# A fused text, state-space and product-key kernel: the dense head's weights as a stage of the next turn, three folded weight pairs, and a backward state sum on VectorE

### What does this kernel compute?

```python
h = concat(tok(x), txt(x_txt))                    # text: fast memory, layernorm, 4 MLP layers
h = h + attn(layernorm(h))                        # two mamba scans, forward and flipped
h = h + ffn(layernorm(h))                         # product-key attention

# attn, per direction: 128 channels, 16 states
xi, z = split(x @ W_in); xi = silu(conv4(xi) + conv_b)
dt, Bm, Cm = split(xi @ W_x); dt = softplus(dt @ W_dt + b_dt)
h_t = exp(dt * A) * h_(t-1) + dt * Bm * xi        # h0 = 0
y = (sum over n of h_t[n] * Cm[n]) + xi * D; out = (y * silu(z)) @ W_out
# attn = concat(out_fwd, flip(out_bwd)) @ merge_W

# ffn, 8 heads, 2 x 64 keys, 64 * 64 table rows a head
sim = einsum(q_pk(x @ Wq_pk), pk_keys)            # (2, T, 8, 64)
top 16 of each half -> 256 sums -> top 16 -> softmax weights and row numbers
k, v = weighted sums of 16 rows of keys_table and values_table
out = causal_softmax(q k^T) v @ Wo
```

### What was edited?

A sixth stage, dense (D), is added. It holds the work on the dense head that the key stage did at its end, and runs in the turn after, on image b, while M and K work on b+1. It uses only the two row banks: each of 16 units has two blocks of 128 rows (before, each of 8 units had four blocks in a pair of banks). The first mean of M no longer waits for the dense weights; the first row broadcast does. On chip, once, three pairs of weights are multiplied: Wq_pk with pk_keys, W_out with merge_W, W_x's first 16 columns with W_dt. The scores go straight into the row banks, and VectorE reads them there. The backward states are summed by a reduction on VectorE, the forward states still by 16 products with the identity. The dense head's exponentials (e01) come later in the key stage and use a small copy of its own scores. The order of the turn is new.

```diff
-TURN = """T M T M T T M M H H T H T M T M H H M T M A M T A T A M A M M M T T M M L L T K K L K K K K L T L K K
-          L K L L K L K T L K T L K K T L K K K"""
+TURN = """M T D M D T M D H D M T D H D D M T D H D T H D D A M T A M M A T M M A T M T M M T M M
+          L L T K K L K K K T K L L K K L T K L L K L K T L K T L K K T L K T K K T"""
...
+                running["D"] = dense(*this)
...
 # VectorE, mix
+                    if r == 1:
+                        v.wait_ge(*mix_v.at(b, "c_b3"))
+                        v.tensor_reduce(y_b, state[:, 1, :, :].rearrange("p n t -> p t n"), AX.X,
+                                        ALU.add).then_inc(*mix_v.of("y_b"))
...
 # VectorE, keys
-                v.wait_ge(*key_a.at(b, "sims"))
-                v.nop(nofuse=True)
-                for q, h in groups:
-                    ins = v.max(topv[:, q, h, 0:8], sims[:, q * H + h, :])
+                for q in range(2):
+                    v.wait_ge(*key_p.at(b, f"sims{q}"))
+                    v.nop(nofuse=True)
+                    ins = v.tensor_copy(own_sims[:, q, :], sims[q][:, RH, :])
...
+                    for h in range(H):
+                        ins = v.max(topv[:, q, h, 0:8], sims[q][:, h, :])
...
 # VectorE, dense: e1n, the four e_parts, same_rank and counts come over from keys, then
+                for u in range(UNITS):
+                    both = row_bank[u % 2][:, 0:2 * UNIT * T].rearrange("p (s n t) -> p s n t", s=2, n=UNIT)
+                    part = dense_w[:, UNIT * u:UNIT * u + UNIT, :]
+                    v.wait_ge(*den_p.at(b, f"unit{u}"))
+                    v.scalar_tensor_tensor(out=part, in0=both[:, 0], scalar=float(TOP),
+                                           in1=e1T[:, :].unsqueeze(1).to_broadcast([128, UNIT, T]),
+                                           op0=ALU.is_gt, op1=ALU.mult).then_inc(*den_v.of(f"e1_{u}"))
+                    v.wait_ge(*den_v.at(b, f"e1_{u}"))
+                    v.tensor_tensor(part, part, both[:, 1], ALU.mult).then_inc(*den_v.of(f"w{u}"))
+                    if u % 2 == 1:
+                        yield
...
 # TensorE, mix
-                    t.wait_ge(*den_v.at(b - 1, f"w{NB // 4 - 1}"))
+                    t.wait_ge(*key_v.at(b - 1, "spread"))
                 mean("", hT[:, :], mix_a.at(b, "stream"))
...
-                    t.wait_ge(*key_a.at(b - 1, "sims"))
+                    t.wait_ge(*den_v.at(b - 1, f"w{UNITS - 1}"))
                 row_group(0)
...
+                t.wait_ge(*mix_v.at(b, "c_f3"))
+                sum_states(0)
                 row_group(14)
+                sum_states(1)
                 row_group(15)
-                sum_states(0)
-                sum_states(1).then_inc(*mix_p.of("y"))
+                sum_states(2)
+                sum_states(3).then_inc(*mix_p.of("y"))
...
-                    ins = mm(mix_bank[0:64, r * T:(r + 1) * T], w_out[:, r, :], yv[:, r, :])
-                ins.then_inc(*mix_p.of("o"))
-                t.wait_ge(*mix_a.at(b, "o"))
-                t.nop(nofuse=True)
-                for r in range(2):
-                    ins = mm(mix_bank[0:64, 256:256 + T], merge[:, r, :], oT[:, r, :], r == 0, r == 1)
+                    ins = mm(mix_bank[0:64, 256:256 + T], w_out[:, r, :], yf[:, r, :], r == 0, r == 1)
...
-                    ins = mm(wide_bank[:, c * T:(c + 1) * T], wq_pk[:, c, :], n2T[:, :])
-                ins.then_inc(*key_p.of("q"))
-                yield
-                t.wait_ge(*key_a.at(b, "q"))
-                for c in range(4):
                     o = 256 * (c % 2)
-                    ins = mm(row_bank[c // 2][0:T, o:o + 256], qp[:, c, :], pk_keys[:, c, :])
-                ins.then_inc(*key_p.of("sims"))
+                    ins = mm(row_bank[c // 2][0:T, o:o + 256], n2T[:, :], wqk[:, c, :])
+                    if c % 2 == 1:
+                        ins.then_inc(*key_p.of(f"sims{c // 2}"))
...
 # TensorE, dense
+                for u in range(UNITS):
+                    if u >= 2:
+                        t.wait_ge(*den_v.at(b, f"w{u - 2}"))
                     t.nop(nofuse=True)
+                    both = row_bank[u % 2]
+                    for n in range(UNIT):
+                        m = UNIT * u + n
                         i = 2 * m % (NK // 2)
+                        mm(both[:, n * T:(n + 1) * T], pick_key[:, m, :], countsT[:, :])
+                        ins = mm(both[:, (UNIT + n) * T:(UNIT + n + 1) * T],
+                                 pick_row[:, i:i + 2, :].rearrange("p i j -> p (i j)"), partsT[:, 2 * m // (NK // 2), :])
+                    ins.then_inc(*den_p.of(f"unit{u}"))
+                    if u % 2 == 1:
+                        yield
```

More of the change, by code:

```diff
@@ L42 @@
 NB = NK * NK // 128
+UNIT = 2
+UNITS = NB // UNIT
 TILES = [t for t in range(T) if t % LEND != LEND - 1]
@@ L244, in fused_embed_kernel @@
         counts = sb("counts", [T, 2, NK])
+        e_rest = counts[:, 0, :].rearrange("t (g k) -> t g k", g=2)
         ident_bf = sb("ident_bf", [128, 128], BF16)
@@ L276, in fused_embed_kernel @@
         dense_sum = head_bank[1][:, 392:392 + T]
+        sims = [row_bank[q][0:T, :].rearrange("t (h k) -> t h k", h=H) for q in range(2)]
+        wqk = W('pk_keys')[0:E, :].rearrange("p (c n) -> p c n", c=4)
+        spare_w = dense_w[:, :, :].rearrange("p m t -> p (m t)")
+        wq_turned = spare_w[:, 0:4 * E].rearrange("p (c e) -> p c e", c=4)
+        out_turned = spare_w[0:E, 256:256 + 2 * DM].rearrange("p (r n) -> p r n", r=2)
+        x_turned = spare_w[0:RK, 512:512 + 2 * DM].rearrange("p (r n) -> p r n", r=2)
         rmax = head_bank[1][0:T, 496:496 + H]
@@ L314, in fused_embed_kernel @@
[L314 to L320, removed]
+                       + ["y", "merged", "mean2", "var2"])
@@ new lines, in fused_embed_kernel @@
+        key_p = signal("key_p", ["sims0", "sims1", "heads", "lend", "rows_turn", "wts_turn"])
+        key_a = signal("key_a", ["heads", "wexp", "lend"])
+        den_v = signal("den_v", ["own_sims", "top_less", "e1n", "hi", "rest", "mid", "last", "lo", "same_rank", "count",
+                                 "same_key", "ranked", "counts"]
+                       + [f"{s}{u}" for u in range(UNITS) for s in ("e1_", "w")])
+        den_a = signal("den_a", ["e01", "turned"])
+        den_p = signal("den_p", ["turned"] + [f"unit{u}" for u in range(UNITS)] + ["sum"])
@@ L333, in turn @@
         def turn(stages, n, i):
-            text, mix, keys, sums_low, sums_high, attend = stages
+            text, mix, keys, dense, sums_low, sums_high, attend = stages
             p = n % 2 if isinstance(n, int) else n.parity
@@ L814, in attend @@
                 yield
-            schedule(v, text, mix, keys, sums_low, sums_high, attend)
+            schedule(v, text, mix, keys, dense, sums_low, sums_high, attend)
         @block.scalar
@@ L845, in mix_stats, with keep_turned, keep_folded @@
                       mix_v.at(b, f"center{i}"), mix_p.at(b, f"var{i}"), (f"square{i}", f"log{i}", f"rstd{i}"))
+            def keep_turned():
+                a.wait_ge(fold_p, 1)
+                a.activation(wq_turned, mix_bank[:, 0:4 * E].rearrange("p (c e) -> p c e", c=4), ACT.Copy)
+                a.activation(out_turned, wide_bank[0:E, 0:2 * DM].rearrange("p (r n) -> p r n", r=2), ACT.Copy)
+                a.activation(x_turned, wide_bank[0:RK, 2 * DM:4 * DM].rearrange("p (r n) -> p r n", r=2),
+                             ACT.Copy).then_inc(fold_a, 1)
+            def keep_folded():
+                a.wait_ge(fold_p, 4)
+                for c in range(2):
+                    a.activation(wqk[:, 2 * c:2 * c + 2, :], row_bank[c][0:E, :].rearrange("p (c n) -> p c n", c=2),
+                                 ACT.Copy)
+                a.activation(w_out, mix_bank[:, 0:DM].rearrange("p (r n) -> p r n", r=2), ACT.Copy)
+                a.activation(w_xdt[:, :, :], mix_bank[:, DM:3 * DM].rearrange("p (r n) -> p r n", r=2),
+                             ACT.Copy).then_inc(fold_a, 1)
             def text(b, p, k):
+                if first(b):
+                    keep_turned()
                 a.wait_ge(*text_p.at(b, "embed"))
@@ L864, in text @@
                     a.preload_act_table_set(LOG_EXP)
+                    if first(b) and i == LAYERS - 1:
+                        keep_folded()
                     yield
@@ L926, in mix @@
                 yield
-                a.wait_ge(*key_p.at(b, "q"))
-                a.activation(qp[:, :, :], wide_bank[:, 0:4 * T].rearrange("p (c t) -> p c t", c=4),
-                             ACT.Copy).then_inc(*key_a.of("q"))
                 yield
-                a.wait_ge(*key_p.at(b, "sims"))
-                if not first(b):
-                    a.wait_ge(*key_v.at(b - 1, "index"))
-                for c in range(2):
-                    ins = a.activation(sims[:, c * H:(c + 1) * H, :],
-                                       row_bank[c][0:T, :].rearrange("t (h k) -> t h k", h=H), ACT.Copy)
```

(97 more changed lines are left out.)

170 lines of the change are left out of this document (77 added, 93 removed).

### Where does the old version spend its time?

One profiled execution on the slowest core, in us unless ns is written; L12 is line 12 of the kernel. 1 busy time (PEld: TensorE's weight loads), 2 busy tenths in 40 slices (PEclk: granted clock), 3 DMA queues, 4 the chain that ended last, 5 costly groups with the idle time before them and its releaser, 6 DMA issues.

```text
span 9419.8 us, 145607 instructions
## 1 busy us (share of the span) xinstructions
PE 7123.2 (76%) x44800; PEld 6352.0 (67%) x44800; DVE 6236.4 (66%) x21768; ACT 2770.3 (29%) x7363; POOL 6030.2 (64%) x6344
## 2 busy tenths in 40 slices
PE   4777777877777777777777787777877777877775
PEld 4666666766666667676666676766766766767665
DVE  5667666676676676766766766667667666676673
ACT  3232232322323323323223233233232332332320
POOL 1666666666666666666666666666666666666666
PEclk7666666667667666666676666666666666666666
DMA  1111111111111111111111111111111111111111
GB/s 40 48 50 46 49 47 46 49 45 47 50 46 48 47 46 50 46 46 50 45 48 49 46 49 45 46 50 46 47 49 46 50 46 47 49 47 46 50 45 47
DMA packets 233708, 444.37 MB, mean 47 GB/s; under 512 B 118976, under 2 KB 131264, under 8 KB 232640
## 3 DMA queue, kind: packets, MB, share of 16 engines
q0 software_dynamic: 202752, 415.64, 16.0%
q1 hardware_dynamic: 22784, 16.10, 0.8%
q10 hardware_dynamic: 7296, 1.85, 0.1%
HBM read 431.33 MB, written 1.85 MB: 46 GB/s over the span
## 4 chain that ended last, share of the span: by engine, by line
PE 43%; DVE 39%; issue 10%; ACT 6%; POOL 1%; DVEq 1%; ACTq 0%; DMA 0%; POOLq 0%; SPq 0%
PE head_bank L1032 14%; PE wide_bank L1032 9%; PE text_bank L1032 7%; PE row_bank L1032 6%; DVE state L552 4%; PE mix_bank L1032 3%; DVE state L716 2%; DVE state L712 2%; DVE dense_w L777 2%; PE hidden_bank L1032 2%; DVE topi L630 1%; ACT hid L861 1%; DVE left L617 1%; DVE topi L629 1%; DVE dense_w L781 1%
## 5 line engine op out<-in xcount | busy, mean ns | idle before, releaser
L413 POOL DMA_INDIRECT G<-table,rows x6336 | 6020.6, 950 | 3345.5 <-issue 1911.7
L1032 PE MATMUL head_bank<-spread,G 128*128 128x128 f32 x12672 | 2002.1, 327 | 51.1 <-DMA G<-table,rows 51.1
L1032 PEld LDWEIGHTS head_bank<-spread,G 128*128 128x128 f32 x12672 | 1917.8, 241 | 71.5 <-issue 68.1
L1032 PE MATMUL row_bank<-bc_parts,own_row 128*128 128x113 bf16 x4096 | 516.7, 292 | 408.2 <-DVE state L562 317.8
L1032 PEld LDWEIGHTS row_bank<-bc_parts,own_row 128*128 128x128 bf16 x4096 | 360.7, 137 | 546.1 <-DVE state L562 394.7
L1032 PE MATMUL text_bank<-hid,wide 128*128 128x77 f32 x2048 | 455.1, 392 | 275.2 <-ACT hid L861 275.2
L1032 PEld LDWEIGHTS text_bank<-hid,wide 128*128 128x128 f32 x2048 | 405.4, 295 | 324.9 <-ACT hid L861 324.9
L1032 PE MATMUL hidden_bank<-hn,wide 128*128 128x77 f32 x2048 | 430.9, 378 | 193.9 <-DVE hn L487 193.9
L1032 PEld LDWEIGHTS hidden_bank<-hn,wide 128*128 128x128 f32 x2048 | 392.9, 286 | 219.7 <-DVE hn L487 212.5
L861 ACT ACTIVATE hid<-hidden_bank,wide 128x77 f32<-128x77 f32 x1024 | 248.2, 326 | 990.5 <-PE hidden_bank L1032 988.9
L1032 PE MATMUL head_bank<-dense_w,dense_tab 128*128 128x113 f32 x4096 | 532.7, 297 | 0.4 <-issue 0.4
(11 more groups left out here) (222 smaller groups left out, 13848.1 us busy)
## 6 DMA issues: line engine op xcount, KB each, us to landing
G<-table,rows POOLq DMA_INDIRECT x6336, 2.5
xin<-patches SPq DMA_DIRECT2D x64, 108.0 KB, 1.9
wide<-wide_w SPq DMA_DIRECT2D x1, 3761.0 KB, 13.4
tok_i<-tokens SPq DMA_DIRECT2D x64, 38.5 KB, 2.8
dense_tab<-table SPq DMA_DIRECT2D x2, 1024.0 KB, 21.4
fused<-res ACTq DMA_DIRECT2D x64, 28.2 KB
slim<-slim_w SPq DMA_DIRECT2D x1, 528.5 KB, 15.0
```

The lines of the kernel that those rows point to most:

```text
L413: g.indirect_dma_start(out=G[:, j, :], out_offset=None, in_=table, in_offset=bass.IndirectOffsetOnAxis(ap=rows[:, p, t:t + 1], axis=0)).th ...
L1032: return t.matmul(o, lhsT, rhs, start=start, stop=stop)
```

### What were the times without the change?

| | before |
|---|---|
| time, median of 3 | 9393.68 us (9384.93 to 9434.01) |
| the profiled execution's own time | 9421.62 us |
| its span | 9419.8 us, 145607 instructions |
| TensorE products busy | 7123.2 us (76%) |
| TensorE weight loads busy | 6352.0 us (67%) |
| VectorE busy | 6236.4 us (66%) |
| GpSimd busy | 6030.2 us (64%) |
| ScalarE busy | 2770.3 us (29%) |
| granted TensorE clock, mean | 0.665 |
| chain that ended last, by engine | TensorE 43%, VectorE 39%, issue 10%, ScalarE 6% |

### What happened to the run time?

Run time stayed within half a per cent, up by 0.44%.

The changed kernel takes 9445.08 us (median of 5, 9439.37 to 9451.58) against 9399.52 us for the kernel before (median of 5, 9384.93 to 9434.01): a ratio of 1.0044, 95% interval [1.0022, 1.0065]. It is slower by a little, where 8560 us was forecast.

What follows compares the result with a forecast made beforehand. The prediction took one chain of waits per turn, 147 us with no engine full, as the bound; 5 + 4 + 5 + 3 + 1 - 3 = 15 us off, less 2 us for collisions, gave 134 us, about 8560 us, range 8150 to 9020.

Steps and rivals of the forecast that it cites:

- the 22 + 19 us become about 36: First mix steps (22 us) and dense head (8 us counts, 11 us weights) run together in about 36 us: 5 us gained.
- The counts were counted as path: End of the turn: the dense head's counts stand alone there for 8 us, with VectorE busy 7.90 us.
- Busy time was taken for length: First stretch: VectorE needs some 34 us with dense units and counts, so the stretch takes about 36 us.
- Scans: In the scans: head sums between the row broadcasts, 3.3 us a piece, leave; some 4 us gained.
- State sums, merge and query folds: TensorE's state sums half gone, 5 us gained; folded merge 1 us; folded query product with two copies saved 3 us.
- Scores read from the row banks: Scores read from row banks and a copy of some on VectorE: 3 us lost, an allowance without a row.
- The way to the other side: First stretch: unit pairs in lockstep with in-order TensorE work make it 55 us, kernel about 9500 us; slower: chance 0.10.

### Why was the prediction wrong?

**The outcome.** The kernel went from 9399.52 to 9445.08 us (ratio 1.0044) although the change removed instructions and put the dense head beside other work. The main cause is that the stretch from one image's last found rows (the kept keys, picked out by VectorE) to the next image's first state product (the start of the scans) grew by 12.0 us a turn, from 43.3 to 55.3 us, and so used up the 12.2 us that were gained behind it. The new order of the turn made it grow. It put two lists of work ahead of the scans, one on VectorE and one on TensorE, that end at the same time, and it laid a text layer into the gap that the dense head's counts left at the end of the turn. With the units of dense weights in one piece and the attention two steps later the kernel took 9279.19 us; with the text layer one key step earlier 9210.19 us; with all three 9015.59 us, and that stretch 44.0 us. These are the same operations in another order, and 430 us of time.

**The step that failed: "the 22 + 19 us become about 36".** The prediction added up the first mix steps (22 us) and the dense head at the turn's end (8 us of counts, 11 us of weights), let VectorE do about 34 us of work in 36, and expected 5 us of gain. By the same instructions in both traces, the time from the last found rows of an image to the first state product of the next went from 43.3 us (9.44 + 16.06 + 17.76) to 55.3 us (9.11 + 5.50 + 40.65). Two things were wrong in it.

*The counts were counted as path.* They were on the chain of waits, 8 us, because they were the last to end. But under them TensorE was turning the row numbers for the gathers, and that ended 7.10 us behind the found rows on average where the counts ended at 9.53: without the counts about 2.4 us of that end would have been free in the old order, not 8 (an estimate from these two times). In the changed kernel VectorE waits for these row numbers, 468.1 us in all or 7.3 us an image, and the end of the turn is 0.3 us shorter. The wait was not fixed either: the new order has a layer of the text stage before the row products in TensorE's list. With that layer one key step earlier, the same place took 4.63 us in place of 9.11, and the kernel 9210.19 us.

*Busy time was taken for length.* VectorE has 34.91 us of work in 47 us. Each engine works through one list in order. TensorE filled the two row banks for a pair of units, then had head sums (weighted sums of table rows), a text step or a mix step to do before the next pair, and VectorE waited 10.4 us an image (666.3 us in all, 4.9 us the longest). With the units in one piece that wait fell to 1.1 us an image and the loop over the units from 23.2 to 12.4 us, and the kernel still took 9438.37 us: head sums, text steps and a mix step had been done inside those waits and now stood behind the loop, and VectorE waited 4.3 us an image for the attention scores, which come behind the last head sum on TensorE. In the changed kernel the scores ended 37.1 us behind the image's first mean (the start of its state-space stage) and VectorE reached them at 37.3. Moving the attention behind the first scan steps alone gave nothing either (9451.29 us): the first state product came 3.3 us earlier and the scans were 3.3 us longer. Both together gave 9279.19 us. So there were two limits of about the same length, and the wait that the trace names was only one of them.

TensorE's granted clock does not explain the growth: from an image's first mean to its first state product it was 0.54 before and 0.55 in the changed kernel. At the end of the turn it fell from 0.73 to 0.50, and there it had a share: in the order with the text layer earlier the row products took 2.25 us at 0.62 and 2.79 us at 0.50, about 0.5 of the 4.5 us that this order gained.

**The other terms.** In numbers the rest of the sum was near, in one term by luck. The row at 4715.39 us by which the prediction priced a piece of the head sums (3.3 us) reads so in the trace of the kernel before, with the names of what it multiplies:

```profile
4715.32 3.38 PE L1032 MATMUL head_bank<-kvT,qT 64*113 64x113 f32 x16
```

- Scans: 4 us were expected from head sums leaving them, and 4.6 us came (35.96 to 31.38 us). That was luck. The row above is the attention scores, and the attention had moved ahead of the scans too: with the attention put back the scans took 34.99 us, so 3.6 of the 4.6 us were its own. The head sums, 4.36 us of TensorE an image in the old scans, made the scans only about 1.0 us shorter by leaving.
- State sums, merge and query folds: 5 + 1 + 3 us were expected, and from the last C product to the first score search 7.6 us came (22.38 to 14.80 us). The backward reduction cost 3.26 us, not the estimated 2.0 us.
- Scores read from the row banks: 3 us were taken off, and the searches hardly noticed (an index search took 222 ns from a bank, 218 ns from SBUF); the key search as a whole grew by 0.6 us (42.98 to 43.62 us).

Together, 12.0 - 4.6 - 7.6 + 0.6 us is the outcome: a turn of 145.06 us instead of 144.58.

**The way to the other side.** The prediction named it: units in pairs, in lockstep with TensorE's work between them, first stretch 55 us, about 9500 us; it gave slower a chance of 0.10. The lockstep was there, and the time was close. But breaking the lockstep alone did not bring the gain back, so the named mechanism was half of it.

**Did the overlap buy anything?** Against doing the dense head first, yes. With the twelve dense steps in one block ahead of the first mix step the kernel took 9936.74 us, 491.66 us more than with the overlap: the first mean came 27.2 us behind the row numbers (5.5 with the overlap) and the first state product another 27.6 us later (40.65). Against the kernel before, whose order is another, it bought nothing until the steps were moved.

**What stays open.** At 9015.59 us the best order is still 456 us above the forecast. Its turn has 44.0 us from the last found rows to the first state product (4.51 + 5.54 + 33.90) where the kernel before had 43.3, so even there this part, with the head sums in it, is no shorter than it was, and the gain is that of the later stretches (101.3 to 94.3 us). Whether head sums taken out of it, with the attention left in time, would go on was not isolated: the run that moved both took 9970.16 us, because the residual sum then waited 464.1 us in all for the attention to release its buffer. The parts of the change (folds, reduction) were not run one by one either; their sizes are read from stretches of the trace.

### What carries over to other kernels?

Work that stands last on the chain of waits may be covering another engine's work that ends just before it: ask what would end the wait if it were gone, and what the new order lays into the gap. When two engines step through several stages in one fixed order, adding their busy times tells little: write down both lists between two common points, and shorten both, since curing the longest wait alone can give nothing. And try the order: three moves of steps, with no operation changed, made 430 us of difference here.

### What did the runs show of the hardware?

The reduction over the states reads 1,808 numbers of a partition with a step of 113 numbers and took 3259 ns, 1.80 ns a number; the reduction of the counts reads 2,048 numbers in a row and took 2286 ns, 1.12 ns a number. The Trainium skill ("SBUF — State Buffer", section "Door 1: The DMA port swizzle") says that accesses that go on to a new 16-byte line pay a penalty, so that four 4-byte numbers are the longest free step. This case's trace agrees in direction, at 1.6 times the time for a number; it is one pair of reductions, and no run changed the step alone.

Searches over 64 scores cost nearly the same from a PSUM bank as from SBUF: 222 and 218 ns for the index search in one trace.

The clock that TensorE was granted changed the price of what stood between the units:

```profile
4686.40:4691.00 4.60, 3.25 (x38) 2.74 (x37) 3.71 (x11) 1.31 (x3) 3.39 (x4) 1.00 0.20 57
4692.00:4696.50 4.50, 2.51 (x10) 2.25 (x11) 0.34 (x2) 2.18 (x7) 3.33 (x4) 0.50 0.19 55
4696.50:4712.00 15.50, 12.93 (x85) 11.90 (x85) 10.42 (x32) 1.66 (x8) 11.84 (x13) 0.50 0.20 54
```

In the first of these stretches the clock stood at 1.00 (2.4 GHz), TensorE was busy for 3.25 of 4.60 us, and 12 products of the head sums took 1.54 us. In the two stretches behind it the clock stood at 0.50 (1.2 GHz), and 10 of them took 2.34 us.
